# Where the 8-bit roundings and the transposes of the down projection stand in a Flamingo block

### Which function is being tuned?

```python
x = x + jnp.tanh(g_xattn[0]) * attention(_layernorm(x), ctx_512, ctx_512)
x = x + jnp.tanh(g_ffn[0]) * ffn(_layernorm(x), w_gate, w_up, w_down)

def act_quant(x):                       # per token
    scale = 127.0 / jnp.clip(jnp.max(jnp.abs(x), axis=-1, keepdims=True), EPS)
    return jnp.clip(jnp.round(x * scale), -128.0, 127.0) / scale
def h_bitlinear(x, w):                  # wq: ternary weights
    return jnp.einsum('bsh,oh->bso', act_quant(fwht(x)), weight_quant(w))
gate, up = h_bitlinear(h, w_gate), h_bitlinear(h, w_up)      # 512 -> 2048
ffn = h_bitlinear(silu(gate) * up, w_down)                   # 2048 -> 512
```

### What does the change do?

Two things move, and no operation is added or removed. In the two loop passes DVE rounds one piece per block from block 9 to 15 and the last piece right behind, instead of four pieces at blocks 10 to 13 and four later (two behind the blocks, two between the next unit's statistics); PE transposes pieces 0 to 3 in blocks 12 to 15, instead of 0 and 1 in blocks 13 and 14 and the others in `project`; ACT's copies follow. The last pass already had this order. In all three transforms with inputs the multiplication that makes `q_int` goes from the end of `input_peak` to the start of `input_round`, that is, behind the `low` operation of the next step instead of ahead of it.

```diff
-            def gate_up(u, chain=None, first=False, turns=13):
+            def gate_up(u, chain=None, first=False):
...
-                    if chain is not None and ob >= turns and (turns < 13 or ob < 15):
-                        turn(chain, ob - turns)
+                    if chain is not None and ob >= 12:
+                        turn(chain, ob - 12)
...
             def project(u):
-                turn(u, 2)
-                turn(u, 3)
+                turn(u, 4)
                 pe.wait_ge(sem("signed"), 2 * NCH)
                 reach(pe, sem("h_done"), u.times(NC, 2 * NC - 1))
                 down(u, 0, q2_t)
-                turn(u, 4)
                 turn(u, 5)
+                turn(u, 6)
                 down(u, 1, q2_t)
-                turn(u, 6)
                 turn(u, 7)
                 down(u, 2, q2_t)
                 down(u, 3, q2_t)
...
-            gate_up(last_u, kept_u, turns=12)
+            gate_up(last_u, kept_u)
...
                     silu(Index(i, 1), ob)
-                    if ob in (13, 14):
-                        turned(Index(i, 0), ob - 13, q2_t)
-                for p in range(2, 8):
+                    if ob >= 12:
+                        turned(Index(i, 0), ob - 12, q2_t)
+                for p in range(4, 8):
                     turned(Index(i, 0), p, q2_t)
...
                 dve.tensor_scalar(f_max[:, 3:4], f_max[:, 2:3], QMAX * C_E, None, ALU.mult).then_inc(sem("f_c"), 1)
+
+            def input_round(n, tb, bank=1):
+
                 dve.wait_ge(sem("f_c"), n.times(5, 5))
                 dve.tensor_scalar(q_int, ps[:, bank, :], f_max[:, 3:4], MAGIC, ALU.mult, ALU.add
                                   ).then_inc(sem("f_qf"), 1)
-
-            def input_round(n, tb):
-
                 dve.wait_ge(sem("f_qf"), n.times(1, 1))
...
-                        if ob >= first_round and (first_round < 10 or ob < 14):
-                            rounding(prev, ob - first_round)
+                        if ob >= 9:
+                            rounding(prev, ob - 9)
                 hidden(u, NC - 1)
-                if first_round < 10:
+                if prev is not None:
                     rounding(prev, 7)
...
                 gates_and_chain(Index(i, 1), Index(i, 0))
-                rounding(Index(i, 0), 4)
-                rounding(Index(i, 0), 5)
                 front_statistics(Index(i, 2), 0)
                 front_statistics(Index(i, 2), 1)
-                dve.wait_ge(sem("c_f"), Index(i, 0).times(1, 1))
-                output(Index(i, 0), 0)
-                rounding(Index(i, 0), 6)
-                rounding(Index(i, 0), 7)
                 front_statistics(Index(i, 2), 2)
                 front_statistics(Index(i, 2), 3)
-                output(Index(i, 0), 1)
-                output(Index(i, 0), 2)
-                output(Index(i, 0), 3)
+                outputs(Index(i, 0))
```

More of the change, by code:

```diff
@@ L1437, in _, with gates_and_chain @@
                 step(b)
-            def gates_and_chain(u, prev, first_round=10):
+            def gates_and_chain(u, prev):
                 reach(dve, sem("a2_done"), u.times(16))
@@ L1493, in _ @@
             split_and_inputs(kept_u, u)
-            gates_and_chain(u, kept_u, 9)
+            gates_and_chain(u, kept_u)
             keep_scales(u)
```

### What does the profiler show before the change?

One profiled execution on the slowest core, in us unless ns is written; L12 is line 12 of the kernel. 1 busy time (PEld: TensorE's weight loads), 2 busy tenths in 40 slices (PEclk: granted clock), 3 DMA queues, 4 the chain that ended last, 5 costly groups with the idle time before them and its releaser, 6 DMA issues.

```text
span 508.0 us, 9893 instructions
## 1 busy us (share of the span) xinstructions
PE 480.0 (94%) x3436; PEld 301.0 (59%) x3436; DVE 399.7 (79%) x772; ACT 320.0 (63%) x504; POOL 214.4 (42%) x313
## 2 busy tenths in 40 slices
PE   3899999999999999899999999999999989989997
PEld 2656665666565444488544578744558854579453
DVE  4779997897877569779889739898947988968781
ACT  3378886687878878976533647732537743488371
POOL 4245456897976444642029144007534203900000
PEclk9999999999999999999999999999999999999999
DMA  7999010010020040000000010000010000000021
GB/s 202 310 349 327 16 32 1 11 34 2 1 84 2 1 167 1 0 3 2 0 2 0 33 51 0 0 0 0 0 62 23 2 0 1 1 1 1 23 79 67
DMA packets 19705, 24.00 MB, mean 47 GB/s; under 512 B 1808, under 2 KB 14480, under 8 KB 19664
## 3 DMA queue, kind: packets, MB, share of 16 engines
q1 hardware_dynamic: 19248, 22.68, 14.2%
q10 hardware_dynamic: 416, 0.79, 0.5%
HBM read 19.26 MB, written 4.19 MB: 46 GB/s over the span
## 4 chain that ended last, share of the span: by engine, by line
PE 63%; issue 15%; DVE 13%; POOL 3%; ACT 3%; DMA 1%; SPq 1%; POOLq 0%; DVEq 0%; ACTq 0%
PE ps L761 12%; PE ps L544 10%; PE ps L843 8%; PE ps L527 8%; PE ps L570 6%; PE ps L793 4%; PE ps L587 4%; DVE wst L1362 2%; DVE reg L1410 2%; PE ps L552 2%; PE ps L617 2%; DVE y_split L1337 2%; DVE wst L1357 1%; DVE mz L1376 1%; PE ps L805 1%
## 5 line engine op out<-in xcount | busy, mean ns | idle before, releaser
L761 PE MATMUL ps<-wst 128*128 128x512 bf16 x512 | 113.8, 379 | 1.5 <-DVE su L1331 1.5
L1193 DVE TENSOR_REDUCE reg<-ps 128x4 f32<-128x512 f32 x128 | 81.9, 684 | 28.8 <-PE ps L544 27.8
L544 PE MATMUL ps<-reg 32*128 32x256 f32 x512 | 88.9, 433 | 1.6 <-DMA reg<-in_k_t 0.8
L493 POOL TENSOR_TENSOR reg_rest<-reg_rest,z_sc 128x1024 f32<-128x1024 f32 x24 | 50.5, 2137 | 86.7 <-DVE z_sc L1400 86.7
L914 ACT ACTIVATE reg<-ps 128x1024 f32<-128x1024 f32 x64 | 65.4, 1022 | 29.7 <-PE ps L552 28.8
L761 PEld LDWEIGHTS ps<-wst 128*128 128x128 bf16 x512 | 49.0, 98 | 58.7 <-DVE su L1331 1.8
L1050 ACT ACTIVATE wst<-wst 128x512 f32<-128x512 f32 x64 | 40.1, 629 | 64.4 <-DVE wst L1357 64.4
L527 PE MATMUL ps<-reg 32*128 32x512 f32 x256 | 73.2, 650 | 0.0
L793 PE MATMUL ps<-had_f,wst 128*128 128x128 f32 x512 | 67.5, 276 | 3.0 <-DVE wst L1362 3.0
L793 PEld LDWEIGHTS ps<-had_f,wst 128*128 128x128 f32 x512 | 64.1, 191 | 6.3 <-DVE wst L1362 3.7
L544 PEld LDWEIGHTS ps<-reg 32*128 32x128 f32 x512 | 60.7, 201 | 6.8 <-ACT reg L936 2.2
(11 more groups left out here) (174 smaller groups left out, 805.9 us busy)
## 6 DMA issues: line engine op xcount, KB each, us to landing
wst<-in_w SPq DMA_DIRECT2D x16, 512.0 KB, 8.3
reg<-in_w SPq DMA_DIRECT2D x8, 512.0 KB, 5.4
out<-x_all SPq DMA_DIRECT2D x16, 256.0 KB, 2.0
x_all<-in_x SPq DMA_DIRECT2D x3, 1024.0 KB, 10.9
reg<-in_k_t SPq DMA_DIRECT2D x32, 32.0 KB, 2.3
reg<-in_v SPq DMA_DIRECT2D x4, 256.0 KB, 3.7
x_all<-in_x ACTq DMA_DIRECT2D x1, 512.0 KB, 4.7
x_all<-in_x ACTq DMA_DIRECT2D x1, 256.0 KB, 3.7
```

The source lines that it names most:

```text
L493: pool.tensor_tensor(z, z, sc, ALU.mult).then_inc(sem("z_scaled"), 1)
L544: last = pe.matmul(ps[:, row_banks(r) + m, 256 * g:256 * g + 256], q_t[n % 4][strip(i), P * h:P * h + P], kpad[n // CHUNK % 2][strip(i), n ...
L761: last = pe.matmul(ps[:, banks[ob % n], :], tern_gu[:, ob // 2, m, j, P * (ob % 2):P * (ob % 2) + P], q1_t[:, j, :], start=(j == 0), stop= ...
L1193: dve.tensor_reduce(neg_max[n % 2][:, g:g + 2, i + m, :], ps[:, row_banks(r) + m, :].rearrange("p (g a t) -> p g a t", g=2, a=2), AX_X, AL ...
```

### How long did it take before?

| | before |
|---|---|
| median of 3 executions | 510.58 us (509.9 to 513.47) |
| the profiled execution: time / span | 509.9 / 508.0 us |
| PE busy | 480.0 us (94%) |
| DVE busy | 399.7 us (79%) |
| ACT busy | 320.0 us (63%) |
| POOL busy | 214.4 us (42%) |
| granted TensorE clock, mean | 0.999 |
| chain that ended last, by engine | PE 63%, issue 15%, DVE 13%, POOL 3%, ACT 3% |

### What was predicted before the run?

The prediction took PE and DVE to bound the kernel by turns where the change acts: DVE in blocks 9 to 15, PE in the projection, both alternating in the transform. 510.6 - 0.8 + 1.6 = 511.4 us, range 508.3 to 514.0.

### Faster or slower?

Run time went up by 0.98%.

The kernel took 517.03 us (median of 11 executions, 513.36 to 518.37) against 510.58 us before (508.46 to 514.95): a ratio of 1.0098, with a 95% interval of 1.007 to 1.0126. It became about 5 us slower. The two medians lie further apart (6.5 us) than the ratio says: it is not their quotient, and the executions of before fall into two groups (six from 508.5 to 510.6 us, five from 513.5 to 515.0 us), with the median at the edge of the lower one. The means, 511.8 and 516.6 us, differ by 4.8 us.

The account below looks back on a forecast made before the run.

Parts of the forecast that it names:

- 0.3 to 0.8 us lost in each of three transforms, some 1.6 us in all: Transforms: with one `low` (about 0.68 us) ahead of `q_int`, PE's next input product starts some 0.6 us later; 1.6 us lost.
- The earlier `low` gives part of it back only where PE waited for it: Transforms: `low`, now ahead of `q_int`, recovers part of the loss only where PE waited for it; no separate size given.
- 0.3 to 0.6 us less per pass, some 0.8 us in all: Loop passes: one transpose group (about 0.45 us) fewer between the down products, start unchanged; 0.8 us gained.
- the start is a draw: Loop passes: down products start 33.6 us after the first gate matmul, against 33.4 us before; counted as no difference.
- The rival: Transforms: `low` sets the pace, 0.5 us back per input rounding, 1 us per projection; 502.6 us; faster by over 1%: 0.04.

### Why was the prediction wrong?

**The main cause.** Of the 5.2 us lost, 4.3 us come from the one DVE operation that turns the input's Hadamard result into shifted integers (`q_int`, 0.75 us) having been put behind the next step's `low` (0.68 us, the subtraction that splits the other unit's transform values) instead of ahead of it. With that alone changed the kernel took 516.63 us, a timed ratio of 1.0101 (1.0027 to 1.0175), and its three transforms took 104.34 us against 100.04 us; with it alone put back they took 100.07 us. It costs by two ways that were each tried in a run of its own, and by a rest. `low` needs a copy by ACT that is not there yet, so a ready operation waits behind one that is not: making DVE wait for this copy with the order kept took 1.69 us. PE's next input product needs `q_int` and starts one `low` later: holding back only this product took 1.80 us. About 0.8 us stays open. It may come from the two acting together, as a late product makes the next copy late and DVE then stands idle 4.1 us behind its scale operations instead of 3.3 us, or from a later `q_b` (the rounding's second operation, which now follows straight on `q_int`): PE's transposes at the last input of each transform wait 0.7 us in all for it, and in neither of those two runs. No run parts these.

**"0.3 to 0.8 us lost in each of three transforms, some 1.6 us in all": half of the mechanism, and a mis-sized term.** The forecast had PE's product start later by one `low`, and that is real: alone it cost 1.80 us, close to the 1.6 us. It put nothing for DVE's idle time. The whole measured 1.54, 1.53 and 1.27 us, 4.3 us in all. The step that failed was to treat the swap as two operations that change places with nothing between them, with one of four hand-overs looked at: the third input's, where the chain of waits showed PE's product 0.14 us behind `q_int`. Just there ACT's copy for the following `low` had been ready for 0.4 us when the last scale operation, which `q_int` waits for, ended. For the other three inputs it ends 0.14 to 0.87 us after that operation, also in the trace of before, and `q_int` filled just this hole. That could have been read ahead of time. The costs also add over the inputs (2.55 us for inputs 1 and 2, 1.58 us for inputs 0 and 3), where the forecast counted one delay per transform.

**"The earlier `low` gives part of it back only where PE waited for it": not seen.** For three inputs of four the copy was not there yet. Even behind the third input, where it was there before, the delays that had gathered ate the gain: counted from the second transform's first `low`, this one starts at 22.31 us (326.38 - 304.07) where it started at 22.27 us (321.11 - 298.84), and `q_int` at 22.91 instead of 21.60 us.

**"0.3 to 0.6 us less per pass, some 0.8 us in all": wrong in sign.** With only the roundings and transposes moved, a pass of the loop took 0.43 us more, 0.86 us in all. Half of the step held: one transpose group fewer stands between the down products, and from the first of them to the next transform it was 15.60 us before (297.13 - 281.53) and 15.16 us with only these moved (298.06 - 282.90), the forecast 0.45 us. The other half failed: "the start is a draw", with the down products 33.6 us behind the first gate matmul instead of 33.4 us. Counted from DVE's first gate operation, the down products start 31.30 us in before (281.53 - 250.23) and 32.15 us in after (287.20 - 255.05). The forecast took the last pass of the kernel before, which has the new order, as its model, and the model was right: the fourth transpose group ends 30.34 us in, against 30.26 us there. It then allowed 1.3 us for one more group behind ACT's copy of the third piece. The group came about as forecast, ending 1.17 us behind the fourth (286.56 and 285.39 us). What failed comes behind it: the first down product waits another 0.64 us for DVE's product of block 14, and the forecast put that at nothing. This too could have been read ahead: in the last pass of the kernel before that product ends 32.09 us in, and 32.09 us in is where it ended after the change. DVE carries seven roundings among the blocks, six of them ahead of that product instead of four; these take 1.18 us or more each, as POOL is multiplying pieces when they start, and 0.68 us once POOL is done.

**The rival** (`low` sets the pace, 0.5 us back at each of twelve roundings, 502.6 us) did not come about: for three inputs of four `low` had no copy to work on at the earlier place, and at the third, where it had one in the trace of before, it started no earlier after the change.

**The range.** Its upper end, 514.0 us, allowed 2.6 us above the predicted 511.4 us, where the transforms came out 2.7 us and the passes 1.7 us above their terms. It also took little of the executions' own spread, which is as large as the effect: single executions of the kernel before ran from 508.3 to 515.6 us.

### What carries over to other kernels?

On an engine that works through its operations in order, before two independent ones are swapped, write down for each when its last operand arrives: put first the one that is ready, above all if another engine waits for it, and, as far as it costs nothing else, keep an independent operation between a producer and its consumer (a step of 1.27 us grew to 1.38 us without it; what that costs the kernel was not measured). A stage that already has the new order is a good model, but read from it every operand that the next stage waits for, and not only the one whose place changes: work moved into the blocks can delay the very product that opens it. Where executions of the same code differ by more than the effect, compare stages by the start of operations on an engine whose records are whole.

### What did the runs show of the hardware?

- The time of a DVE rounding depends on what POOL does. Here are two roundings of the kernel after in its timeline, one while POOL works on its pieces and one when it has ended:

```profile
284.76 1.18 DVE L1408 TENSOR_SCALAR reg<-reg_rest 128x1024 bf16<-128x1024 f32 x1
...
288.27 0.68 DVE L1408 TENSOR_SCALAR reg<-reg_rest 128x1024 bf16<-128x1024 f32 x1
```

  POOL's line in the same timeline shows that it ended at 285.40 us, between the two:

```profile
268.28 17.12 POOL L493 TENSOR_TENSOR reg_rest<-reg_rest,z_sc 128x1024 f32<-128x1024 f32 x8 [30.05 <-DVE z_sc L1398]
```

  This agrees with the Trainium skill, SBUF — State Buffer, section "Who interferes with whom": a VectorE `tensor_scalar` that runs in a 2-port mode contends with GpSimd for a shared pair of ports, which one of them holds for a whole instruction. The trace does not tell which mode the roundings ran in. A rounding moved to where POOL is still working became 0.5 us longer, two in each pass of the loop.
- The same code up to the first `low` took 215.60 to 220.16 us in the eight traces. Part of it lies at the very start: in the first 40 us, in which the DMA engines are 99% busy, PE has 206 matmuls recorded before and 176 after.
- In three of the eight traces the granted TensorE clock fell at the start of the last transform, right behind a 1.7 us pause of PE that the traces of before and after have too. From the end of the pause to the last instruction these three took 62.0 to 62.1 us and the five others 60.4 to 60.5 us. The windows of the run with `q_int` alone moved (PE, PEld, DVE, ACT, POOL busy, then the clock, DMA share and GB/s):

```profile
440.00:450.00 10.00, 9.33 (x77) 5.45 (x76) 10.00 (x15) 5.26 (x8) 8.80 (x4) 1.00 0.01 2
450.00:460.00 10.00, 8.30 (x63) 7.78 (x62) 5.07 (x9) 7.50 (x12) 0.00 (x0) 0.83 0.00 0
460.00:470.00 10.00, 10.00 (x75) 9.34 (x75) 8.06 (x11) 8.51 (x16) 0.00 (x0) 1.00 0.01 2
```

  A mean of 0.83 over 10 us is some 3.4 us at the lower of the two levels, 1.2 GHz. The code at neither place is changed, and both the clock and the start blur the timed ratios.
